# Two attention blocks: unsplit scores, probabilities and values in the first, unsplit weighting of the values in the second

## The chip, the core and the metric

The kernel runs on one core of a Trainium2 chip. A core has a matmul engine (PE, with its weight loads shown as PEld), a vector engine (DVE), an activation engine (ACT), a general engine (POOL) and a queue that issues transfers (SP). They run side by side and wait for each other through semaphores only. The metric is the device time of one execution in microseconds (us); three runs of the kernel before gave 2579.75, 2582.6 and 2584.59.

## The reference

A residual stream `x` of 8 batches x 128 tokens x 512 features goes through four layers, each an attention followed by a feed-forward block, with a layer norm ahead of every block. The change touches two attentions, which both end in `x = x + ...`:

```
# layer 0: 32 query heads and 8 key/value heads of 128, RMS norm on q and k
q = rmsnorm(x @ Wq.T, q_norm_w); k = rmsnorm(ctx @ Wk.T, k_norm_w); v = ctx @ Wv.T
scores = q @ k.T / sqrt(128) + mask
out = softmax(scores) @ v ; out @ Wo.T
# layer 1: 32 query heads and 8 key/value heads of 16
scores = (x @ Wq) @ (ctx @ Wk).T * 16**-0.5
out = softmax(scores) @ (ctx @ Wv) ; out @ Wo
```

All arrays are float32.

## The kernel before

The stages follow each other: norm, attention 0, norm, feed-forward 0, norm, attention 1 and so on. Within a stage each engine has its own list of instructions, written by hand as a function `step` that is called once per unit of work; a list is in order, and an instruction at its head that waits holds up all that is behind it.

**Splitting.** A float32 number is split into a high part (type `F32R`, written by a copy on ACT) and a low part (the rest, written by a subtraction on DVE). `mm3` (lines 55 to 59) then makes a product out of three matmuls: high x high, high x low, low x high. `S.pair` makes the two tiles. A matmul takes a stationary operand (loaded as weights) and a moving one.

**Attention 0** (`attn0_stage`) has 64 units: 8 groups of 4 heads, times 8 batches. In unit u the PE does, in this order: `score(u)`, the projection of k and v for unit u+1, `project_out(u-1)`, half of the projection of q for u+2, `turn_p(u)` (four transposes, line 430), `turn_kq(u+1)`, a quarter of the q projection, `weigh_v(u)`, and the last quarter. Around it, DVE adds the mask to the scores (L625, L628), takes the row maximum (L630), normalises q (L598) and the probabilities (L636), and makes the low parts of v (L603), the turned probabilities (L643), the turned q (L610), the turned k (L613) and the output (L647). ACT makes the exponentials and the high parts. In most units DVE and ACT also split a piece of the next group's weights (L584, L589, L594). A loop of 16 units runs three times; the last 15 units stand behind it.

`score` was made of two matmuls per head: the high part of q against both parts of k side by side (256 columns, L422), and the low part of q against the high part of k (128 columns, L423). The two halves of the result are added by DVE with the mask, in two steps.

**Attention 1** (`attn1_stage`) has 32 steps: 4 chunks of 8 heads, times 8 batches. In a step the PE does `score(b+1)` (two half-arrays of 64 rows), `turn_o(b-1)` (L987), `turn_p(b)` (L969), half of a projection for a later chunk, `project_out(b-1)`, and `weigh_v(b)`: for each of 8 heads, the turned probabilities are loaded as weights and v moves, 32 columns for the high part (both parts of v, L979) and 16 for the low part (L981). DVE copies one half of the result (L1180), adds the other (L1182) and divides by the sum (L1185). The turned probabilities are split by ACT (L1078) and DVE (L1171), each in two halves. In half of the steps ACT and DVE also write masked copies of k (L1055, L1143); ACT does so ahead of the second four exponentials, for which the next step's second score waits.

## Time and profile before

| | |
|---|---|
| median of three runs | 2582.6 us |
| the profiled execution: its own time | 2576.43 us |
| its span (first to last instruction) | 2574.4 us |
| mean granted clock of TensorE | 0.928 |
| attention 0, units | 52 to 680 us of the span |
| attention 1, steps | 990 to 1219 us of the span |

The span is 2.0 us shorter than the time of the same execution. The profile says how long an instruction was busy, and how long its engine stood idle ahead of it and who released it. Matmuls overlap: a matmul's recorded duration runs on past the start of the next one, so the pace of PE is read from start to start, and a wait shorter than the overlap doesn't show as idle time.

### The profile page before, as it was taken

Reading aid. Unit: us, or ns where it says so; the run is one execution under the profiler, and the core shown is the slowest. Engines: PE = TensorE matmul, PEld = TensorE weight load, DVE = VectorE, ACT = ScalarE, POOL = GpSimd, SP = SyncE. Lnnn points to the kernel's source line nnn. Section 1 sums busy time; section 2 is a strip of 40 time slices with the busy share of each in tenths; the row PEclk is TensorE's granted clock in tenths of the full one; section 3 lists DMA queues with packets and bytes.
Section 4 is the critical chain, followed back from the end, with each engine's and each line's share of the span. In section 5 each row is a group of like instructions: output and inputs, shape, how many; then the busy total and the mean of one; then the engine's idle time right before and its main releaser. Section 6 shows DMA issues by size and latency. Waiting matters only on the chain. (4 is left out here: it accounts for less than half of the span.)

```text
span 2574.4 us, 35801 instructions
## 1 busy us (share of the span) xinstructions
PE 2222.9 (86%) x12142; PEld 1854.5 (72%) x12142; DVE 1687.6 (66%) x3392; ACT 1207.1 (47%) x3672; POOL 325.6 (13%) x398
## 2 busy tenths in 40 slices
PE   4999999999699989998799999999999598267842
PEld 4888888888578867776679888888888476156621
DVE  6777777777633455777546646556467688885389
ACT  4665656665422226775144435345354326643343
POOL 1222222222100001000001101011010020010000
PEclk9999999999899998998899999999999799688976
DMA  4100111000011100000110001001000310002000
GB/s 148 42 17 26 42 42 42 17 25 1 25 49 49 49 16 21 13 4 1 43 64 18 33 26 34 18 25 33 17 18 1 107 29 1 0 1 78 23 1 33
DMA packets 25569, 79.40 MB, mean 31 GB/s; under 512 B 3393, under 2 KB 9281, under 8 KB 20033
## 3 DMA queue, kind: packets, MB, share of 16 engines
q1 hardware_dynamic: 25408, 77.31, 8.6%
q8 instruction: 95, 1.56, 0.3%
q14 instruction: 66, 0.53, 0.1%
HBM read 75.20 MB, written 2.10 MB: 30 GB/s over the span
## 5 line engine op out<-in xcount | busy, mean ns | idle before, releaser
L57 PE MATMUL banks<-m_nT_hi,a_w_q_hi 128*128 128x256 f32 x512 | 150.1, 293 | 4.8 <-DVE a_w_q_lo L1747 4.8
L519 ACT ACTIVATE a_probs<-a_probs,a_neg_max 128x128 f32<-128x128 f32 x256 | 99.8, 391 | 103.8 <-DVE a_neg_max L630 103.8
L59 PE MATMUL banks<-m_nT_hi,a_w_q_lo 128*128 128x256 f32 x512 | 144.7, 283 | 0.0
L58 PE MATMUL banks<-m_nT_lo,a_w_q_hi 128*128 128x256 f32 x512 | 144.4, 282 | 0.0
L1640 ACT ACTIVATE a_pT_hi<-banks 128x1024 fp32r<-128x1024 f32 x64 | 65.9, 1029 | 142.5 <-PE banks L1511 142.5
L1732 DVE TENSOR_TENSOR a_pT_lo<-banks,a_pT_hi 128x1024 fp32r<-128x1024 f32 x64 | 78.3, 1223 | 69.0 <-ACT a_pT_hi L1640 69.0
L1612 ACT ACTIVATE a_probs<-banks,a_neg_max 128x256 f32<-128x256 f32 x256 | 117.7, 478 | 9.7 <-DVE a_neg_max L1700 9.6
L57 PE MATMUL banks<-a_w_o_hi,a_oT_hi 128*128 128x512 f32 x288 | 117.1, 407 | 2.3 <-DVE a_oT_lo L647 1.4
L57 PE MATMUL banks<-a_w_q_hi,m_nT_hi 128*128 128x512 f32 x256 | 107.9, 422 | 10.9 <-DVE a_w_q_lo L584 9.5
L58 PE MATMUL banks<-a_w_o_lo,a_oT_hi 128*128 128x512 f32 x288 | 115.7, 402 | 0.0
L59 PE MATMUL banks<-a_w_o_hi,a_oT_lo 128*128 128x512 f32 x288 | 115.4, 401 | 0.0
L1650 ACT ACTIVATE a_oT_hi<-banks 128x512 fp32r<-128x512 f32 x64 | 38.3, 598 | 139.4 <-PE banks L59 139.4
L1530 PE MATMUL banks<-a_w_o_hi,a_oT_hi 128*128 128x512 f32 x256 | 101.7, 397 | 2.1 <-ACT a_oT_hi L1650 2.1
L57 PEld LDWEIGHTS banks<-m_nT_hi,a_w_q_hi 128*128 128x128 f32 x512 | 97.7, 191 | 7.8 <-DVE a_w_q_lo L1747 5.1
L1531 PE MATMUL banks<-a_w_o_lo,a_oT_hi 128*128 128x512 f32 x256 | 101.5, 396 | 0.0
L59 PE MATMUL banks<-a_w_q_hi,m_nT_lo 128*128 128x512 f32 x256 | 101.4, 396 | 0.0
L58 PE MATMUL banks<-a_w_q_lo,m_nT_hi 128*128 128x512 f32 x256 | 101.0, 395 | 0.0
L58 PEld LDWEIGHTS banks<-m_nT_lo,a_w_q_hi 128*128 128x128 f32 x512 | 98.0, 191 | 2.7
L57 PE MATMUL banks<-m_nT_hi,f_w_gu_hi 128*128 128x512 f32 x224 | 89.6, 400 | 10.0 <-DVE f_w_gu_lo L797 10.0
L59 PEld LDWEIGHTS banks<-m_nT_hi,a_w_q_lo 128*128 128x128 f32 x512 | 97.6, 191 | 0.0
L1063 ACT ACTIVATE a_probs<-banks,a_neg_max 128x128 f32<-128x128 f32 x256 | 91.2, 383 | 3.0 <-DVE a_neg_max L1148 3.0
L804 DVE TENSOR_TENSOR f_prod<-f_gated,banks 128x512 f32<-128x512 f32 x28 | 19.3, 688 | 111.5 <-PE banks L59 111.5
(461 smaller groups left out, 7421.0 us busy)
## 6 DMA issues: line engine op xcount, KB each, us to landing
a_raw_q<-in_L_xattn_Wq SPq DMA_DIRECT2D x16, 1024.0 KB, 4.9
a_raw_o<-in_L_xattn_Wo SPq DMA_DIRECT2D x16, 1024.0 KB, 5.0
f_raw_gu<-in_L_ffn_Wgu SPq DMA_DIRECT2D x7, 1024.0 KB, 4.9
a_raw_kv<-in_L_xattn_Wkv SPq DMA_DIRECT2D x12, 512.0 KB, 5.6
f_weights<-in_L_ffn_gate_up SPq DMA_DIRECT2D x22, 256.0 KB, 5.9
f_raw_d<-in_L_ffn_Wd SPq DMA_DIRECT2D x7, 512.0 KB, 3.6
f_weights<-in_L_ffn_down SPq DMA_DIRECT2D x11, 256.0 KB, 3.3
m_x<-in_x SPq DMA_DIRECT2D x1, 2048.0 KB, 8.5
```

Source lines behind the costliest of these rows:

```text
L57: pe.matmul(out, sh, mh, start=first, stop=False)
L58: pe.matmul(out, sh, ml, start=False, stop=False)
L59: return pe.matmul(out, sl, mh, start=False, stop=last)
L519: act.activation(probs[:, h, :], probs[:, h, :], ACT.Exp, bias=neg_max[:, h:h + 1], accum_out=sums[:, h:h + 1]).then_inc(s.exped, 1)
L804: dve.tensor_tensor(prod[:, u % 2, :], gated[:, u % 2, :], U[u % 2], ALU.mult).then_inc(s.multiplied, 1)
L1063: act.activation(probs[:, b % 2, n, :], scores[:, j, h, :], ACT.Exp, bias=neg_max[:, b % 2, n:n + 1], accum_out=sums[:, b % 2, n:n + 1]).t ...
L1530: pe.matmul(Y, oT[0][:, tile_of(h)], w_o[0][:, h], start=h == 0, stop=False)
L1531: pe.matmul(Y, oT[0][:, tile_of(h)], w_o[1][:, h], start=False, stop=False)
L1612: act.activation(probs[:, h, :], scores[:, h, :], ACT.Exp, bias=neg_max[:, h:h + 1], accum_out=sums[:, h:h + 1]).then_inc(s.exped, 1)
L1640: act.activation(pT[0][:], PT, ACT.Copy).then_inc(s.pT_hi, 1)
L1650: act.activation(oT[0][:], O, ACT.Copy).then_inc(s.oT_hi, 1)
L1732: dve.tensor_tensor(pT[1][:], PT, f32(pT[0][:]), ALU.subtract).then_inc(s.pT_split, 1)
```

## The change

In attention 0, k, q, v and the turned probabilities become plain float32 tiles. `score` is one matmul of 128 columns per head, `weigh_v` is one of 512 columns. DVE's subtractions for v, q, k and the probabilities go, and one of the two additions of the mask; the turned k is now scaled by DVE alone (ACT did its high part before). The scores use two banks in turn, so `score` no longer waits until DVE has read the ones before. In attention 1, v and the turned probabilities become plain float32; ACT copies the first four heads of the probabilities and DVE the other four, side by side; DVE's low parts and the adding of the two halves of the output go, so that the division reads the matmul's bank directly.

```diff
@@ attn0: tensor engine
             def score(i, u):
-                pe.wait_ge(s.kT_split, primed(i, UNITS, u + 1))
-                pe.wait_ge(s.qT_split, primed(i, UNITS, u + 1))
-                pe.wait_ge(s.masked, primed(i, UNITS, u))
+                pe.wait_ge(s.kT_copied, primed(i, UNITS, u + 1))
+                pe.wait_ge(s.qT_copied, primed(i, UNITS, u + 1))
                 for h in range(QUAD):
-                    pe.matmul(SCORES[:, h], qT[0][:, h], kT_both[:], start=True, stop=False)
-                    last = pe.matmul(SCORES[:, h, 0], qT[1][:, h], kT[0], start=False, stop=True)
+                    last = pe.matmul(SCORES[:, u % 2, h], qT[:, h], kT[:], start=True, stop=True)
                 last.then_inc(s.scored, 1)
...
-                pe.matmul(B_O[:], v[0][:, u % 2], pT[0][:], start=True, stop=False)
-                pe.matmul(B_O[:], v[1][:, u % 2], pT[0][:], start=False, stop=False)
-                pe.wait_ge(s.pT_split, primed(i, UNITS, u + 1))
-                pe.matmul(B_O[:], v[0][:, u % 2], pT[1][:], start=False, stop=True).then_inc(s.pv_made, 1)
+                pe.matmul(B_O[:], v[:, u % 2], pT[:], start=True, stop=True).then_inc(s.pv_made, 1)
@@ attn0: vector engine
             def read_turned(i, u):
-                dve.wait_ge(s.qT_hi, nth(i, UNITS, u + 1))
-                dve.tensor_tensor(qT[1][:], B_QT.rearrange("p (h t) -> p h t", h=QUAD), f32(qT[0][:]),
-                                  ALU.subtract).then_inc(s.qT_split, 1)
-                dve.wait_ge(s.kT_hi, nth(i, UNITS, u + 1))
-                dve.scalar_tensor_tensor(out=kT[1], in0=B_KT, scalar=kq_w[:], in1=f32(kT[0]),
-                                         op0=ALU.mult, op1=ALU.subtract).then_inc(s.kT_split, 1)
+                dve.wait_ge(s.k_turned, nth(i, UNITS, u + 1))
+                dve.tensor_scalar(kT[:], B_KT, kq_w[:], None, ALU.mult).then_inc(s.kT_copied, 1)
...
-                dve.tensor_tensor(probs[:], SCORES[:, :, 0], mask[:].unsqueeze(1).to_broadcast([P, QUAD, P]),
-                                  ALU.add).then_inc(s.half_masked, 1)
-                dve.wait_ge(s.half_masked, nth(i, UNITS, u + 1))
-                dve.tensor_tensor(probs[:], SCORES[:, :, 1], probs[:], ALU.add).then_inc(s.masked, 1)
+                dve.tensor_tensor(probs[:], SCORES[:, u % 2], mask[:].unsqueeze(1).to_broadcast([P, QUAD, P]),
+                                  ALU.add).then_inc(s.masked, 1)
@@ attn1: tensor engine
-                    first = (c + b // NB) * (4 * HD) + (h // QUAD) * (2 * HD)
-                    pe.matmul(O[:, 2 * h * HD:2 * (h + 1) * HD], pT[0][:, h], v_flat[:, b % NB, bass.ds(first, 2 * HD)],
-                              start=True, stop=False)
-                    last = pe.matmul(O[:, 2 * h * HD:(2 * h + 1) * HD], pT[1][:, h], v_flat[:, b % NB, bass.ds(first, HD)],
-                                     start=False, stop=True)
+                    first = (c + b // NB) * (2 * HD) + (h // QUAD) * HD
+                    last = pe.matmul(O[:, h * HD:(h + 1) * HD], pT[:, h], v[:, b % NB, bass.ds(first, HD)],
+                                     start=True, stop=True)
@@ attn1: activation engine
-                for j in range(2):
-                    act.wait_ge(s.p_turned, nth(c, 2 * NB, 2 * b + j + 1))
-                    act.activation(pT[0][:, QUAD * j:QUAD * (j + 1)], PT[:, j].rearrange("p (h q) -> p h q", q=P),
-                                   ACT.Copy).then_inc(s.pT_hi, 1)
+                act.wait_ge(s.p_turned, nth(c, 2 * NB, 2 * b + 1))
+                act.wait_ge(s.o_made, nth(c, NB, b))
+                act.activation(pT[:, 0:QUAD], PT[:, 0].rearrange("p (h q) -> p h q", q=P),
+                               ACT.Copy).then_inc(s.pT_low_copied, 1)
@@ attn1: vector engine
-                for j in range(2):
-                    dve.wait_ge(s.pT_hi, nth(c, 2 * NB, 2 * b + j + 1))
-                    dve.tensor_tensor(pT[1][:, QUAD * j:QUAD * (j + 1)], PT[:, j].rearrange("p (h q) -> p h q", q=P),
-                                      f32(pT[0][:, QUAD * j:QUAD * (j + 1)]), ALU.subtract).then_inc(s.pT_split, 1)
+                dve.wait_ge(s.p_turned, nth(c, 2 * NB, 2 * b + 2))
+                dve.wait_ge(s.o_made, nth(c, NB, b))
+                dve.tensor_copy(pT[:, QUAD:], PT[:, 1].rearrange("p (h q) -> p h q", q=P)).then_inc(s.pT_high_copied, 1)
...
-                dve.tensor_copy(o_sum[:], o_parts[:, :, 1, :]).then_inc(s.summed, 1)
-                dve.wait_ge(s.summed, nth(c, 2 * NB, 2 * b + 1))
-                dve.tensor_tensor(o_sum[:], o_parts[:, :, 0, :], o_sum[:], ALU.add).then_inc(s.summed, 1)
                 dve.wait_ge(s.inverted, nth(c, NB, b + 1))
-                dve.wait_ge(s.summed, nth(c, 2 * NB, 2 * b + 2))
-                dve.tensor_tensor(o_n[:].rearrange("p (h d) -> p h d", d=HD), o_sum[:],
+                dve.tensor_tensor(o_n[:].rearrange("p (h d) -> p h d", d=HD), O[:, 0:P].rearrange("p (h d) -> p h d", d=HD),
                                   inv_sums[:].unsqueeze(2).to_broadcast([P, HEADS, HD]), ALU.mult).then_inc(s.o_normed, 1)
```

On PE, from the end of one unit of attention 0 (`weigh_v` and the last quarter of the q projection, L57 to L59) into the next unit's `score`; `a_v` is the value tile, `a_pT` the turned probabilities. Before:

```order
L438 MATMUL banks<-a_pT_hi,a_v_hi 128x512
L439 MATMUL banks<-a_pT_hi,a_v_lo 128x512
L441 MATMUL banks<-a_pT_lo,a_v_hi 128x512
L57 MATMUL banks<-a_w_q_hi,m_nT_hi 128x512
L58 MATMUL banks<-a_w_q_lo,m_nT_hi 128x512
L59 MATMUL banks<-a_w_q_hi,m_nT_lo 128x512
L422 MATMUL banks<-a_kT_both,a_qT_hi 128x256
L423 MATMUL banks<-a_kT_both,a_qT_lo 128x128
```

and of the changed kernel:

```order
L434 MATMUL banks<-a_pT,a_v 128x512
L57 MATMUL banks<-a_w_q_hi,m_nT_hi 128x512
L58 MATMUL banks<-a_w_q_lo,m_nT_hi 128x512
L59 MATMUL banks<-a_w_q_hi,m_nT_lo 128x512
L420 MATMUL banks<-a_kT,a_qT 128x128 x4
L57 MATMUL banks<-a_w_kv_hi,c_cT_hi 128x256
```

Three matmuls have become one (L434), and four pairs (L422 and L423, the pair stands once above) have become four single ones (L420); nothing else on PE has moved.

On DVE, the second half of a unit of attention 0, from the normalised probabilities to the low part of the output. Before:

```order
L636 TENSOR_TENSOR a_probs<-a_probs,a_inv_sums 128x512
L603 TENSOR_TENSOR a_v_lo<-banks,a_v_hi 128x128
L606 TENSOR_SCALAR a_k_n<-banks,a_k_rstd 128x128
L619 TENSOR_TENSOR m_x<-m_x,banks 128x512
L643 TENSOR_TENSOR a_pT_lo<-banks,a_pT_hi 128x512
L610 TENSOR_TENSOR a_qT_lo<-banks,a_qT_hi 128x512
L613 SCALAR_TENSOR_TENSOR a_kT_both<-banks,a_kq_w,a_kT_both 128x128
L647 TENSOR_TENSOR a_oT_lo<-banks,a_oT_hi 128x512
```

and of the changed kernel:

```order
L620 TENSOR_TENSOR a_probs<-a_probs,a_inv_sums 128x512
L594 REGISTER_ALU
L596 TENSOR_SCALAR a_k_n<-banks,a_k_rstd 128x128
L605 TENSOR_TENSOR m_x<-m_x,banks 128x512
L600 TENSOR_SCALAR a_kT<-banks,a_kq_w 128x128
L629 TENSOR_TENSOR a_oT_lo<-banks,a_oT_hi 128x512
```

L603, L643 and L610 are gone, and L613 is L600; the order of what is left is the same.

On DVE, the end of a step of attention 1, from the turned output's low part (`a_oT_lo`) to the divided output (`a_o_n`), in a step with masked copies of k. Before:

```order
L1153 TENSOR_TENSOR a_oT_lo<-banks,a_oT_hi 128x128
L1170 REGISTER_ALU
L1171 TENSOR_TENSOR a_pT_lo<-banks,a_pT_hi 128x512
...
L1158 TENSOR_TENSOR m_x<-m_x,banks 128x512
L1177 RECIPROCAL a_inv_sums<-a_sums 128x8
...
L1143 SCALAR_TENSOR_TENSOR a_kM_lo<-a_k_raw,a_head_mask,a_kM_hi 128x512
L1180 COPY a_o_sum<-banks 128x128
L1182 TENSOR_TENSOR a_o_sum<-banks,a_o_sum 128x128
L1185 TENSOR_TENSOR a_o_n<-a_o_sum,a_inv_sums 128x128
```

and of the changed kernel:

```order
L1131 TENSOR_TENSOR a_oT_lo<-banks,a_oT_hi 128x128
L1147 REGISTER_ALU
L1149 COPY a_pT<-banks 128x512
L1135 REGISTER_ALU
L1136 TENSOR_TENSOR m_x<-m_x,banks 128x512
L1154 RECIPROCAL a_inv_sums<-a_sums 128x8
...
L1121 SCALAR_TENSOR_TENSOR a_kM_lo<-a_k_raw,a_head_mask,a_kM_hi 128x512
L1158 TENSOR_TENSOR a_o_n<-banks,a_inv_sums 128x128
```

Two subtractions of 512 columns have become one copy (L1149), and the three instructions on the output one (L1158).

## Rows read from the trace of the kernel before

**Rows 1.** Two stretches by engine: length, busy us (instructions), clock, DMA share, GB/s.
```profile
110.00:680.00 570.00, 557.25 (x3176) 472.62 (x3174) 434.74 (x806) 338.40 (x1361) 137.13 (x226) 0.99 0.08 27
990.00:1219.00 229.00, 212.44 (x1225) 171.97 (x1223) 164.31 (x356) 157.24 (x636) 13.40 (x10) 0.89 0.03 9
```

**Rows 2.** Timeline, attention 0, PE: start, duration, line, operands, count [idle before <-releaser].
```profile
201.16 0.39 PE L438 MATMUL banks<-a_pT_hi,a_v_hi 128*128 128x512 f32 x1
...
201.85 0.40 PE L57 MATMUL banks<-a_w_q_hi,m_nT_hi 128*128 128x512 f32 x1
...
202.56 0.28 PE L422 MATMUL banks<-a_kT_both,a_qT_hi 128*128 128x256 f32 x1
...
203.42 0.34 PE L57 MATMUL banks<-a_w_kv_hi,c_cT_hi 128*128 128x256 f32 x1
```

**Rows 3.** Unsplit float32 matmuls of a later stage: timeline, then durations min/median/max by line.
```profile
2417.80 1.02 PE L2453 MATMUL banks<-a_features,a_pT 128*128 128x512 f32 x2
...
2418.67 1.05 PE L2429 MATMUL banks<-a_kT,a_qT 128*128 128x128 f32 x8
...
L2429 PE MATMUL banks<-a_kT,a_qT x64: 272/275/377, 2412.7 to 2425.0; 128*128 128x128 f32 x64
```

**Rows 4.** PE's transposes of the probabilities (L430), by line, then single units.
```profile
L430 PE MATMUL banks<-m_ident,a_probs x256: 270/272/329, 52.2 to 678.6; 128*128 128x128 f32 x128
...
130.67 0.60 PE L430 MATMUL banks<-m_ident,a_probs 128*128 128x128 f32 x4
...
140.79 0.66 PE L430 MATMUL banks<-m_ident,a_probs 128*128 128x128 f32 x4 [0.36 <-DVE a_probs L636]
...
199.48 0.60 PE L430 MATMUL banks<-m_ident,a_probs 128*128 128x128 f32 x4
...
209.01 0.60 PE L430 MATMUL banks<-m_ident,a_probs 128*128 128x128 f32 x4
...
224.67 0.60 PE L430 MATMUL banks<-m_ident,a_probs 128*128 128x128 f32 x4
...
370.93 0.60 PE L430 MATMUL banks<-m_ident,a_probs 128*128 128x128 f32 x4
...
385.13 0.60 PE L430 MATMUL banks<-m_ident,a_probs 128*128 128x128 f32 x4
```

**Rows 5.** Timeline, attention 0, DVE from the scores to the normalised probabilities.
```profile
203.62 0.69 DVE L625 TENSOR_TENSOR a_probs<-banks,a_mask 128x512 f32<-128x512 f32 x1 [0.24 <-PE banks L423]
...
204.34 0.69 DVE L628 TENSOR_TENSOR a_probs<-banks,a_probs 128x512 f32<-128x512 f32 x1
...
207.69 0.69 DVE L636 TENSOR_TENSOR a_probs<-a_probs,a_inv_sums 128x512 f32<-128x512 f32 x1
```

**Rows 6.** Timeline, attention 1, PE in one step, and a later step's second score.
```profile
1097.05 0.33 PE L987 MATMUL banks<-m_ident,a_o_n 128*128 128x128 f32 x1 [0.21 <-DVE a_o_n L1185]
...
1099.95 0.40 PE L59 MATMUL banks<-a_w_o_hi,a_oT_lo 128*128 128x512 f32 x1
...
1100.50 0.28 PE L979 MATMUL banks<-a_v,a_pT_hi 128*128 x1
...
1102.38 0.51 PE L57 MATMUL banks<-a_kM_hi,a_qT_hi 64*128 64x512 f32 x2
...
1103.55 0.33 PE L987 MATMUL banks<-m_ident,a_o_n 128*128 128x128 f32 x1 [0.21 <-DVE a_o_n L1185]
...
1025.38 0.50 PE L57 MATMUL banks<-a_kM_hi,a_qT_hi 64*128 64x512 f32 x1 [0.25 <-ACT a_probs L1063]
```

**Rows 7.** The same step on DVE, and PE's turning of the output (L987) over the stage.
```profile
1099.67 1.29 DVE L1171 TENSOR_TENSOR a_pT_lo<-banks,a_pT_hi 128x512 fp32r<-128x512 f32 x2 [1.27 <-ACT a_pT_hi L1078]
...
1102.48 0.29 DVE L1180 COPY a_o_sum<-banks 128x128 f32<-128x128 f32 x1 [0.82 <-PE banks L981]
...
1103.21 0.29 DVE L1185 TENSOR_TENSOR a_o_n<-a_o_sum,a_inv_sums 128x128 f32<-128x128 f32 x1
...
L987 PE MATMUL banks<-m_ident,a_o_n x32: 327/330/477, 996.8 to 1218.3; 128*128 128x128 f32 x32
```

More of the change, by code:

```diff
@@ L333, in attn0_stage @@
         q_n = S.sb("q_n", [P, QUAD, HD])
-        kT_both = S.sb("kT_both", [P, 2, P], F32R)
-        kT = kT_both[:, 0], kT_both[:, 1]
-        qT = S.pair("qT", [P, QUAD, P])
-        v = S.pair("v", [P, 2, HD])
+        kT = S.sb("kT", [P, P])
+        qT = S.sb("qT", [P, QUAD, P])
+        v = S.sb("v", [P, 2, HD])
         probs = S.sb("probs", [P, QUAD, P])
@@ L523, in step @@
                 act.wait_ge(s.p_turned, nth(i, UNITS, u + 1))
-                act.activation(pT[0][:], B_PT[:], ACT.Copy).then_inc(s.pT_hi, 1)
+                act.activation(pT[:], B_PT[:], ACT.Copy).then_inc(s.pT_copied, 1)
                 if units_from(i, u) > 1:
@@ L871, in attn1_stage @@
         inv_sums = S.sb("inv_sums", [P, HEADS])
-        pT = S.pair("pT", [P, HEADS, P])
-        o_sum = S.sb("o_sum", [P, HEADS, HD])
+        pT = S.sb("pT", [P, HEADS, P])
         o_n = S.sb("o_n", [P, P])
@@ L1023, in _ @@
             score(0, 0)
-            pe.wait_ge(s.v_split, 2)
+            pe.wait_ge(s.v_copied, 2)
             step(0, 0, first=True)
@@ L1101, in _ @@
                 act.wait_ge(s.v_turned, half + 1)
-                act.activation(v[:, 4 * half:4 * half + 4, :, 0, :],
-                               TURNED_V[:, half, :].rearrange("p (b h d) -> p b h d", b=4, d=HD),
-                               ACT.Copy).then_inc(s.v_val_hi, 1)
+                act.activation(v[:, 4 * half:4 * half + 4, :], TURNED_V[:, half, :].rearrange("p (b n) -> p b n", b=4),
+                               ACT.Copy).then_inc(s.v_copied, 1)
             exps(0, 0, 0)
@@ L1192, in _ @@
             lo_q(0, 0)
-            for half in range(2):
-                dve.wait_ge(s.v_val_hi, half + 1)
-                tiles = slice(4 * half, 4 * half + 4)
-                dve.tensor_tensor(v[:, tiles, :, 1, :],
-                                  TURNED_V[:, half, :].rearrange("p (b h d) -> p b h d", b=4, d=HD),
-                                  f32(v[:, tiles, :, 0, :]), ALU.subtract).then_inc(s.v_split, 1)
             row_max(0, 0, 0)
```

62 lines of the change are left out of this document (28 added, 34 removed).

## The prediction

> **What bounds the kernel now.** I read the busy time of each engine by stretch first, then the timeline of PE from start to start in both attentions, then the other engines only where PE had to wait. In attention 0 PE is the bound: in 570 us it is busy for 557, at a clock of 0.99 (the full level, 2.4 GHz), while DVE has 435 and ACT 338 [rows 1]. So a microsecond less on DVE is worth nothing there, except where PE is waiting for DVE. In attention 1 PE is busy for 212 of 229 us, at a clock of 0.89; DVE and ACT have 164 and 157, so waits go back and forth more, and some of the stretch runs at the half level, 1.2 GHz [rows 1].
>
> How much PE waits in attention 0 is read from its own pace, since recorded durations overlap the next start. The transposes of the probabilities come once per unit. Between two units without delay they are 9.53 us apart (199.48 to 209.01), and in the slowest ordinary unit 10.12 (130.67 to 140.79), where PE is released by DVE's normalised probabilities, L636 [rows 4]. The first unit starts its transposes at 52.2 and the last at 678.2 (four of them, the last of which starts at 678.6), so 63 intervals take 626.0 us, and 63 x 9.53 would be 600.4. The surplus is 25.6 us. Two intervals hold a jump of the loop: 209.01 to 224.67 and 370.93 to 385.13, with 6.1 and 4.7 us over 9.53 [rows 4]. What is left, 14.8 us, is PE waiting for DVE, mostly in units where DVE and ACT also split weights. In an ordinary unit L636 ends at 208.38 and PE needs it at 209.01, so the slack is 0.63 [rows 4, 5].
>
> **The change part by part. Attention 0, PE's own work.** The trace has unsplit float32 matmuls in a later stage. L2429 is 8 batches x 4 chunks = 32 matmuls in the code and 64 in the trace, so one unsplit matmul is two instructions [rows 3]. Eight of 128 columns take 1.05 us, of which the last lasts 0.275, so one comes every (1.05 - 0.275) / 7 = 0.111 us, with its load. Two of 512 columns take from 2417.80 to the next group's start at 2418.67: 0.87 us for one unsplit matmul [rows 3]. Against this:
> - `weigh_v` before: three split matmuls, from 201.16 to 201.85 = 0.69 us [rows 2]. Now 0.87: +0.18.
> - `score` before: from 202.56 to 203.42 = 0.86 us [rows 2]. Now 4 x 2 x 0.111 = 0.89: +0.03.
>
> Together +0.21 us per unit, x 64 = +13.4 us, all on the engine that is the bound.
>
> **Attention 0, what PE waited for.** From the scores to the normalised probabilities DVE loses one of its steps: L628 starts 0.72 us behind L625, and without it the chain is 0.72 shorter [rows 5]. The largest delay of an ordinary unit is 10.12 - 9.53 = 0.59 [rows 4], so it fits in. DVE's other subtractions (probabilities, q, v) also go, which lets it take the weights earlier, and the copy of k that it gains is 128 columns against two subtractions of 512. In the other direction the output comes later: `weigh_v` ends 0.18 later, and DVE's last subtraction with it. But PE also reaches the transposes 0.21 later, so nothing is lost. I take all 14.8 us as gone. What is late next is PE itself. If half of the waits stayed, 7.4 us would be kept. The jumps (10.8 us) I leave as they are. The last two units have less PE work around them and are chains of waits; there I count the 0.72 twice: -1.4 us. Attention 0: +13.4 - 14.8 - 1.4 = -2.8 us, between +4.6 (half of the waits stay) and -5.
>
> ACT's copy of q and DVE's copy of k now stand ahead of `score` each by one hop instead of two; both ended well ahead of it, so that is worth nothing. The two score banks take away a wait that PE didn't feel (L628 ends at 205.0, and the next `score` comes 9.53 after 202.56).
>
> **Attention 1, PE's own work.** Weighting loads 16 tiles of weights per step: from 1100.50 to 1102.38, 1.88 us or 0.118 each, whatever the columns (32 or 16) behind them [rows 6]. Now it is 8 unsplit matmuls, again 16 loads, at 0.111 by the nearest row, with 16 columns behind each. I count 0. Bounds: 16 x (0.111 - 0.118) = -0.1 us per step, and by the row of L2429's durations, were loads not to overlap at all, 16 x (0.275 - 0.118) = +2.5; nothing in [rows 3] looks like the second.
>
> The Trainium skill, "TensorE: Matmul & The Clock Gate", section "Weight-path perf modes", says that weights are loaded by a faster path when the tile is full and the type is not FP32. By that rule the split type could have loaded faster than the unsplit one, and this change would pay for it 16 times a step. The trace does not bear it out: 0.118 for a split load and 0.111 for an unsplit one.
>
> **Attention 1, waits.** In a plain step PE starts `weigh_v` at 1100.50. The matmul ahead started at 1099.95, and one of 512 columns takes 0.23 (0.69 / 3), so it waited 0.32 us, for DVE's low part, which itself follows ACT's copy [rows 2, 6, 7]. Now DVE and ACT copy side by side: both are done before PE is through with the projection. Then the output: L1180 starts at 1102.48, L1185 at 1103.21, and PE is released at 1103.55, after 0.21 us of recorded idle time [rows 6, 7]. Without L1180 and L1182 the chain is 0.73 us shorter, and the wait goes. Together 0.32 + 0.21 = 0.53 per plain step, half of the 32. In the other half ACT is the late one: it makes masked copies of k before its second exponentials, and the second score waits for these (1025.38) [rows 6]. ACT has one copy of 512 less per step. Its cost is half of what two take; DVE's pair, which follows it at the same pace, takes 1.29, so about 0.6. I take 0.5 for these steps as well, since the shorter output chain is theirs too. The sum is 16 x 0.53 + 16 x 0.5 = -16.5 us. Bounds: only the plain steps gain, -8.5; or all steps come down from their mean, (1218.3 - 996.8) / 31 = 7.15, to 6.50 - 0.53 = 5.97 [rows 6, 7], which is 32 x 1.18 = -38. That would need PE at the full clock throughout. At 0.89 the half level holds 22% of 229 = 50 us; a quarter of that more or less moves the time by about 6 us either way, and I count 0.
>
> Ahead of the steps DVE's two subtractions for v go; PE is then waiting for exponentials anyway: 0.
>
> **The sum.** Against the profiled execution's own 2576.4 us (span 2574.4): -2.8 - 16.5 = -19.3, so 2557.1. The median of the runs lies 6.2 above that execution; with it, 2563 us.
>
> **Rivals.**
> 1. *A drain at each change of type.* Split and unsplit matmuls stand side by side now, four changes per unit in attention 0 and two per step in attention 1. If PE had to finish one kind before it starts the other, each change would cost what a matmul's record lasts beyond the next start: 0.39 - 0.23 = 0.16 [rows 2]. That is 320 x 0.16 = +51 us, and 2614. From 0.06 per change on the kernel is slower. Against it: the transposes, unsplit too, stand between split matmuls, and a unit with nine of them still takes 9.53. No row shows the very change. Chance 0.08.
> 2. *Unsplit loads are slow.* The rule of the Trainium skill above would have it so. If each unsplit load took twice the 0.118 of a split one, attention 1 pays 1.88 x 32 = +60 us: 2623. [Rows 3] speak against it. Chance 0.02.
> 3. *PE's passes count, DVE's waits stay.* In attention 0 the extra 13.4 us are certain, the waits are not. If half stay there (+7.4) and only the plain steps of attention 1 gain (+8.0), the time is 2563 + 15.4 = 2578. Nothing but the length of DVE's list speaks for it. Chance 0.12.
> 4. *ACT binds half of attention 1*: only the plain steps gain, attention 0 as forecast: 2563 + 8 = 2571. Chance 0.18.
> 5. *Fewer waits also lift the clock* in attention 1: 6 to 15 us more than forecast, 2548 to 2557. PE fell to the half level in stretches where it waited; whether it fell because of that no row tells. Chance 0.15.
>
> **How the numbers follow.** The forecast, 2563, has the remaining 0.45 (2557 to 2569). This kernel's measurements tell no change from about 0.2%, 5.2 us: faster means under 2577.4, slower over 2587.8. The forecast and rivals 4 and 5 are faster, as is a third of rival 3: 0.82. The rest of rival 3 is within 0.2%: 0.08. Rivals 1 and 2 are slower: 0.10. For 8 in 10 the range goes from 2545, into rival 5, to 2580, which takes in rivals 3 and 4 and leaves out 1 and 2.
>
> **What would show it.** In the changed kernel's profile: each score's matmuls twice per head at 0.11, `weigh_v` of attention 0 at 0.87 from start to start, ordinary units of attention 0 at 9.7 us with hardly any spread and hardly a wait for the normalised probabilities; in attention 1 plain steps of 6.0, 16 loads per step at 0.11 to 0.12, PE without waits for the turned probabilities and the divided output. I am wrong if units of attention 0 go to 10 us or more (rival 1), if the loads are over 0.12 (rival 2), if the wide spread of units stays (rival 3), or if steps with masked copies stay as long as they are (rival 4).

## The result, and the profile after

The changed kernel takes 2542.69 us (median of 4 runs, 2541.70 to 2544.85) against 2581.80 for the kernel before on the same chip (4 runs, 2579.75 to 2584.59): 39 us less, a ratio of 0.9849, 95% interval 0.9832 to 0.9866. Forecast were 2563 us and a range from 2545, so the sign was right, the gain was twice the forecast, and the time lies 2.3 us below the range. The profiled execution went from 2576.4 to 2541.70 us, 34.7 less (span 2574.4 to 2539.7).

The busy time by stretch comes first, as in [rows 1]: attention 0 from behind its first units to its last transposes, and the 31 steps of attention 1. Columns are the length, then PE, its weight loads, DVE, ACT, POOL with their instructions, the clock, DMA.

```profile
110.00:667.00 557.00, 551.80 (x3119) 459.89 (x3117) 317.33 (x576) 322.41 (x1302) 136.72 (x226) 1.00 0.08 28
984.90:1183.10 198.20, 192.60 (x1200) 162.06 (x1198) 125.69 (x255) 137.86 (x590) 12.21 (x9) 0.93 0.04 10
```

The same stretches of the kernel before, for the subtraction:

```profile
110.00:678.00 568.00, 556.17 (x3170) 471.91 (x3168) 432.82 (x803) 337.80 (x1360) 137.13 (x226) 0.99 0.08 27
996.80:1218.30 221.50, 205.98 (x1198) 167.01 (x1198) 159.79 (x348) 152.16 (x621) 12.12 (x9) 0.90 0.03 9
```

DVE has 115 us less to do in attention 0, and that alone is worth little: PE is busy for 556 of 568 us before and for 552 of 557 after. In attention 1 PE's idle time falls from 15.5 to 5.6 us, and its clock rises from 0.90 to 0.93.

PE in one ordinary unit of attention 0, from the timeline (start, duration, line, operands, count); it answers to [rows 2]:

```profile
222.63 1.02 PE L434 MATMUL banks<-a_pT,a_v 128*128 128x512 f32 x2
...
224.19 1.05 PE L420 MATMUL banks<-a_kT,a_qT 128*128 128x128 f32 x8
225.00 0.36 PE L57 MATMUL banks<-a_w_kv_hi,c_cT_hi 128*128 128x256 f32 x1
```

Between L434 and L420 stand three split matmuls of 0.23, so the unsplit weighting takes 224.19 - 222.63 - 0.69 = 0.87 us, as forecast (before: 0.69). The scores take 225.00 - 224.19 = 0.81 (before: 0.86; forecast: 0.89). From unit to unit, as in [rows 4]:

```profile
L426 PE MATMUL banks<-m_ident,a_probs x256: 270/272/328, 53.6 to 667.0; 128*128 128x128 f32 x128
...
199.47 0.60 PE L426 MATMUL banks<-m_ident,a_probs 128*128 128x128 f32 x4
209.16 0.60 PE L426 MATMUL banks<-m_ident,a_probs 128*128 128x128 f32 x4
220.95 0.60 PE L426 MATMUL banks<-m_ident,a_probs 128*128 128x128 f32 x4
...
366.53 0.60 PE L426 MATMUL banks<-m_ident,a_probs 128*128 128x128 f32 x4
378.40 0.60 PE L426 MATMUL banks<-m_ident,a_probs 128*128 128x128 f32 x4
```

Ordinary units are 9.69 apart with hardly any spread (five take some 9.87, the first 9.80), where before they went from 9.52 to 10.12, the first to 10.37. The two intervals with a jump of the loop are 11.79 and 11.87; before they were 15.66 and 14.20. All 63 intervals take 613.0 us instead of 626.0.

A plain step of attention 1, first PE, then ACT's and DVE's copies and DVE's output; it answers to [rows 6, 7]:

```profile
1130.81 0.40 PE L59 MATMUL banks<-a_w_o_hi,a_oT_lo 128*128 128x512 f32 x1
1131.05 1.88 PE L960 MATMUL banks<-a_v,a_pT 128*128 x16
1132.86 0.50 PE L57 MATMUL banks<-a_kM_hi,a_qT_hi 64*128 64x512 f32 x2
...
1133.76 0.33 PE L966 MATMUL banks<-m_ident,a_o_n 128*128 128x128 f32 x1
...
1130.12 0.61 ACT L1057 ACTIVATE a_pT<-banks 128x512 f32<-128x512 f32 x1
...
1129.41 0.68 DVE L1149 COPY a_pT<-banks 128x512 f32<-128x512 f32 x1
...
1132.97 0.29 DVE L1158 TENSOR_TENSOR a_o_n<-banks,a_inv_sums 128x128 f32<-128x128 f32 x1 [0.92 <-PE banks L960]
...
L966 PE MATMUL banks<-m_ident,a_o_n x32: 327/330/477, 984.9 to 1183.1; 128*128 128x128 f32 x32
```

Both copies are done (1130.73 and 1130.09) before PE needs them at 1131.05, one matmul of 0.23 behind 1130.81, so that wait is gone. The 16 loads take 1.81 here, 0.113 each, and 1.78 in most steps (1119.41 to 1121.19, say). Split loads kept the same pace in those steps of the kernel before in which PE had not waited ahead of them (here 1.77 us, 0.111 each; 1.88 where it had waited, [rows 6]):

```profile
1079.63 0.40 PE L59 MATMUL banks<-a_w_o_hi,a_oT_lo 128*128 128x512 f32 x1
1079.87 0.18 PE L979 MATMUL banks<-a_v,a_pT_hi 128*128 x1
...
1081.64 0.50 PE L57 MATMUL banks<-a_kM_hi,a_qT_hi 64*128 64x512 f32 x1
```

The divided output is done at 1133.26 and PE comes for it at 1133.76: no wait. The 31 steps went from 221.5 to 198.2 us.

Beside attention, the program is as it was: the stretch between the two attentions and all that follows attention 1 differ by under 1 us, and the first unit comes 1.4 us later.

### The profile page after: what moved, and what is told of

Its sections match the earlier page's. It is cut to its first block and busy times, and to the rows that moved or that the text cites. A ratio compares the mean times of both kernels' runs of the same rounds, so it can differ in the third digit from the quotient of the medians.

```text
span 2539.7 us, 35298 instructions
## 1 busy us (share of the span) xinstructions
PE 2207.4 (87%) x12078; PEld 1838.7 (72%) x12078; DVE 1519.6 (60%) x3038; ACT 1174.5 (46%) x3576; POOL 325.1 (13%) x398
## 5 line engine op out<-in xcount | busy, mean ns | idle before, releaser
L57 PE MATMUL banks<-m_nT_hi,a_w_q_hi 128*128 128x256 f32 x512 | 149.5, 292 | 5.0 <-DVE a_w_q_lo L1714 4.8
L59 PE MATMUL banks<-m_nT_hi,a_w_q_lo 128*128 128x256 f32 x512 | 144.1, 282 | 0.0
L57 PE MATMUL banks<-a_w_q_hi,m_nT_hi 128*128 128x512 f32 x256 | 133.4, 521 | 10.9 <-DVE a_w_q_lo L576 9.4
L57 PE MATMUL banks<-a_w_o_hi,a_oT_hi 128*128 128x512 f32 x288 | 114.7, 398 | 3.0 <-DVE a_oT_lo L1131 1.5
L59 PE MATMUL banks<-a_w_o_hi,a_oT_lo 128*128 128x512 f32 x288 | 115.0, 399 | 0.0
L629 DVE TENSOR_TENSOR a_oT_lo<-banks,a_oT_hi 128x512 fp32r<-128x512 f32 x64 | 44.3, 692 | 116.7 <-ACT a_oT_hi L521 116.7
L57 PEld LDWEIGHTS banks<-m_nT_hi,a_w_q_hi 128*128 128x128 f32 x512 | 97.1, 190 | 8.1 <-DVE a_w_q_lo L1714 5.1
L59 PE MATMUL banks<-a_w_q_hi,m_nT_lo 128*128 128x512 f32 x256 | 102.1, 399 | 0.0
L517 ACT ACTIVATE a_pT<-banks 128x512 f32<-128x512 f32 x64 | 38.2, 597 | 131.3 <-PE banks L426 131.3
L57 PE MATMUL banks<-m_nT_hi,f_w_gu_hi 128*128 128x512 f32 x224 | 89.6, 400 | 9.8 <-DVE f_w_gu_lo L779 9.8
L59 PEld LDWEIGHTS banks<-m_nT_hi,a_w_q_lo 128*128 128x128 f32 x512 | 96.9, 189 | 0.0
```

Source lines behind the costliest of these rows:

```text
L57: pe.matmul(out, sh, mh, start=first, stop=False)
L59: return pe.matmul(out, sl, mh, start=False, stop=last)
L517: act.activation(pT[:], B_PT[:], ACT.Copy).then_inc(s.pT_copied, 1)
L629: dve.tensor_tensor(oT[1][:], B_O.rearrange("p (h t) -> p h t", h=QUAD), f32(oT[0][:]), ALU.subtract).then_inc(s.oT_split, 1)
```

## Two places that the forecast had left out

**The jump of the loop.** Timeline of the kernel before at the first jump: the last work of the loop's body, the first behind the jump, the first behind the second jump, and DVE's low part, the last thing PE waits for in the body ahead of the first.

```profile
211.15 0.39 PE L441 MATMUL banks<-a_pT_lo,a_v_hi 128*128 128x512 f32 x1
...
211.84 0.40 PE L59 MATMUL banks<-a_w_q_hi,m_nT_lo 128*128 128x512 f32 x1
215.18 0.58 PE L422 MATMUL banks<-a_kT_both,a_qT_hi 128*128 128x256 f32 x1 [2.94 <-issue]
...
376.99 0.38 PE L422 MATMUL banks<-a_kT_both,a_qT_hi 128*128 128x256 f32 x1 [2.81 <-issue]
...
210.27 0.69 DVE L643 TENSOR_TENSOR a_pT_lo<-banks,a_pT_hi 128x512 fp32r<-128x512 f32 x1 [0.23 <-ACT a_pT_hi L524]
```

The same place in the changed kernel, where the last thing that PE waits for in the body is ACT's copy:

```profile
212.16 0.40 PE L59 MATMUL banks<-a_w_q_hi,m_nT_lo 128*128 128x512 f32 x1
214.42 1.13 PE L420 MATMUL banks<-a_kT,a_qT 128*128 128x128 f32 x8 [1.86 <-issue]
...
371.89 1.13 PE L420 MATMUL banks<-a_kT,a_qT 128*128 128x128 f32 x8 [1.96 <-issue]
...
209.79 0.60 ACT L517 ACTIVATE a_pT<-banks 128x512 f32<-128x512 f32 x1 [2.49 <-PE banks L426]
```

From the end of the awaited instruction to PE's first instruction behind the jump there are 215.18 - 210.96 = 4.22 and 214.42 - 210.39 = 4.03 us. What differs is the work that PE had queued behind that wait: before it ended 1.28 us later (212.24), now 2.17 us later (212.56). So the idle time is 2.94 before and 1.86 now. The profile puts it down to no other engine ("issue"). At both of these jumps a transfer on an instruction queue begins some 1.2 us behind that release, in the slice from 212.0 before and from 211.5 after, while PE is still at its queued work. Slices of both, with DMA share and GB/s at the end, and the queues from 211 to 216 in the kernel before (transfers, MB, share):

```profile
212.00:212.20 0.20, 0.20 (x2) 0.00 (x0) 0.00 (x0) 0.20 (x2) 0.00 (x0) 1.00 0.38 82
```

```profile
211.50:211.70 0.20, 0.20 (x2) 0.00 (x0) 0.00 (x0) 0.00 (x0) 0.00 (x0) 1.00 0.35 82
```

```profile
q8 instruction: 2, 0.03, 2.9%
q14 instruction: 1, 0.01, 0.5%
```

PE goes on about 3 us after the transfer begins. The Trainium skill, "Runtime: NRT & Kernel Launch", section "Instruction fetch mechanics", says that a branch to code outside the loaded pages forces a DMA fetch before the engine can go on, which is one reason why kernels prefer to be unrolled. The trace agrees, with those 3 us.

In the kernel before PE also fell from 2.4 to 1.2 GHz behind the jump (granted clock 0.50 in the first of these two slices, the third column from the end), in the changed one it didn't (1.00):

```profile
216.00:218.00 2.00, 2.00 (x11) 2.00 (x11) 0.79 (x2) 0.00 (x0) 0.00 (x0) 0.50 0.01 4
```

```profile
216.00:218.00 2.00, 2.00 (x15) 1.78 (x14) 1.56 (x3) 0.68 (x3) 0.28 (x1) 1.00 0.01 4
```

**The half clock level in attention 1.** Summed over sixty slices of the 31 steps, as twice (1 - granted clock) times the length, PE spends 44.0 of 221.5 us at the half level before, and 28.0 of 198.2 after; work done at 1.2 GHz takes twice its time, so 16.0 us less are worth 8.0. PE's idle time gives another 15.5 - 5.6 = 9.9. The rest of the 23.3 us, 5.4, is PE's busy time counted at the full level (184.0 to 178.6): in 22 of the steps before, the weighting took 0.10 us longer because PE had waited ahead of it, which is 2.2 of it; the remainder is not resolved.

## The experiments

The ratios are to the kernel before on the same chip, with their 95% intervals. Half level and idle time are PE's in the 31 steps of attention 1, from the profiled execution.

**One attention at a time.** `e1_attn0_only` and `e2_attn1_only` are the kernel before with one of the two changed functions.

```diff
# e1, in attn0_stage, with all that belongs to it (attn1_stage as before):
-                pe.matmul(B_O[:], v[0][:, u % 2], pT[0][:], start=True, stop=False)
...
+                pe.matmul(B_O[:], v[:, u % 2], pT[:], start=True, stop=True).then_inc(s.pv_made, 1)
# e2, in attn1_stage, with all that belongs to it (attn0_stage as before):
-                    pe.matmul(O[:, 2 * h * HD:2 * (h + 1) * HD], pT[0][:, h], v_flat[:, b % NB, bass.ds(first, 2 * HD)],
...
+                    last = pe.matmul(O[:, h * HD:(h + 1) * HD], pT[:, h], v[:, b % NB, bass.ds(first, HD)],
...
```

> The kernel before with the change in attention 0 alone. Theory A (the two parts are independent, and each brings what the two traces show): 63 intervals of attention 0 take 613 us as in the changed kernel, 31 steps of attention 1 take 221.5 as before, the profiled execution falls by 12, and the median of the runs by 12 (0.9953). Theory B (part of what attention 0 gains is only there because attention 1 changed): less than 8 us. By the prediction's own sum it would be 3 us (0.999).

> The kernel before with the change in attention 1 alone. Theory A (independent parts): 31 steps of attention 1 take 198 us instead of 221.5, attention 0 stays at 626, the median falls by 23 (0.991), and the stretch at the half clock level is about 28 us of the 198, as in the changed kernel, instead of 44. Theory B (the higher clock in attention 1 comes from the lighter work ahead of it): the waits go (15 us), the half level stays at about 44 us, and the median falls by 15 (0.994). The prediction's sum has 16.5.

Measured: 0.995 (0.9933 to 0.9966) and 0.9903 (0.9885 to 0.9921), 11.4 and 22.6 us on that chip. Their product is 0.9853, the changed kernel's ratio 0.9849: the parts add up. In e1 the 63 intervals take 613.3 us, as in the changed kernel. Attention 1 is unchanged there, and yet its steps took 228.6 us and not 221.5, with 61.7 us at the half level: the old attention 1 scatters from execution to execution. In e2 the steps take 200.8 us with 33.5 at the half level, below both profiles of the old attention 1 (44.0 and 61.7), so the higher clock comes with attention 1's own change, not from what stands ahead of it. Theory A held for both.

**Which half of attention 0.** `e3_split_weigh` puts the split weighting back, `e4_split_score` the split scores; the rest is the changed kernel.

```diff
# e3, in weigh_v (with VectorE's low parts of v and pT, and their waits):
-pe.matmul(B_O[:], v[:, u % 2], pT[:], start=True, stop=True).then_inc(s.pv_made, 1)
+pe.matmul(B_O[:], v[0][:, u % 2], pT[0][:], start=True, stop=False)
+pe.matmul(B_O[:], v[1][:, u % 2], pT[0][:], start=False, stop=False)
+pe.wait_ge(s.pT_split, primed(i, UNITS, u + 1))
+pe.matmul(B_O[:], v[0][:, u % 2], pT[1][:], start=False, stop=True).then_inc(s.pv_made, 1)
# e4, in score (with the split copies of q and k and the mask in two steps):
-last = pe.matmul(SCORES[:, u % 2, h], qT[:, h], kT[:], start=True, stop=True)
+pe.matmul(SCORES[:, h], qT[0][:, h], kT_both[:], start=True, stop=False)
+last = pe.matmul(SCORES[:, h, 0], qT[1][:, h], kT[0], start=False, stop=True)
```

> The changed kernel with the weighting of the values in attention 0 split again (three matmuls, low parts by VectorE); scores stay unsplit. Ordinary units 9.53 us instead of 9.69: 59 x -0.16 = -9.4 us. Theory A (the idle time at a jump of the loop is counted from the last wait that PE's sequencer has to pass, here again VectorE's low part of the probabilities): both jumps are back at about 2.9 us idle with the half clock level after it, +3.1 each, and with the last two units +1.5 the time is about 1 us from the changed kernel's (2541 to 2544). Theory B (the jump's idle time got shorter for another reason): jumps stay at 1.9 us, and the time is 8 us less, 2535. If VectorE's waits of 14.8 us come back as well, 2550 or more.

> The changed kernel with the scores in attention 0 split again (two score halves, mask in two steps); the weighting stays unsplit. Ordinary units 9.66 to 9.7 us. Theory A (the last wait ahead of the jump is ScalarE's copy of the turned probabilities): the jumps stay at 1.9 us idle without the half level. VectorE's chain from the scores to the probabilities is 0.72 longer again, so a part of the 14.8 us of waits comes back: 2543 to 2550. Theory B (the score banks, no longer double, or the first instruction after the jump set the idle time): jumps at 2.9 us again, 2550 to 2556.

Measured: e3 0.9837 (0.982 to 0.9855), e4 0.994 (0.9924 to 0.9956), slower than either theory had it. In e3 ordinary units are 9.52 to 9.56 with the same lack of spread, so VectorE's waits did not come back with the low parts of the values. In e4 the unit without a wait is 9.75, and the spread is back, up to 10.32: without jumps and tail its 59 intervals take 587.7 us, 59 x 9.75 are 575.3, so 12.4 us of waits. VectorE's chain from the scores on is what had made PE wait, not the length of its list: from 110 to 650 us VectorE is busy for 412 us in the kernel before, 367 in e4 and 355 in e3, and of these two only e4 has the waits. The edit of e4 also brings back the low parts of q and k and the single set of score banks; its trace has PE idle at the transposes of the probabilities (19 places, released by the normalised probabilities), a little at the transpose of k, and at the scores behind the jumps only. So the unsplit scores brought more than all of attention 0's gain (19.0 us of the 63 intervals in e3, 13.0 in the changed kernel), and the unsplit weighting costs 9.69 - 9.55 = 0.14 us per unit. All 63 intervals of e3 take 607.0 us, 6.0 less than in the changed kernel: -9.3 in the units, +2.6 in the jumps, where 6.2 were expected, and +0.7 in the last two.

The jumps: in e3 VectorE's low part is the last wait again and the idle time is back at 2.81 and 2.58 us; in e4 it is ScalarE's copy, and the first idle time is 1.75 (the second 2.02). Timelines of e3, then of e4:

```profile
212.75 1.13 PE L421 MATMUL banks<-a_kT,a_qT 128*128 128x128 f32 x8 [2.81 <-issue]
```

```profile
218.00 0.38 PE L422 MATMUL banks<-a_kT_both,a_qT_hi 128*128 128x256 f32 x1 [1.75 <-issue]
```

For the idle time theory A holds. For the clock it doesn't hold strictly: behind 2.81 us PE stayed at 2.4 GHz, and behind 1.75 us it fell for some 3 us (slices right behind the jump, of e3 and of e4):

```profile
214.00:216.00 2.00, 2.00 (x16) 1.86 (x15) 1.90 (x3) 0.63 (x3) 0.00 (x0) 1.00 0.01 4
```

```profile
220.00:222.00 2.00, 2.00 (x10) 1.90 (x9) 1.87 (x3) 0.66 (x3) 0.00 (x0) 0.50 0.01 4
```

These two are the exceptions. Thirteen profiles have the loop, with two jumps each. At the six jumps with 2.57 to 2.94 us of idle time (before, e2, e3) the clock fell at five; at the twenty with 1.65 to 2.21 us it fell at one. So the idle time doesn't settle the clock, but goes with it; why the two exceptions came out the other way stays open.

**The jump itself.** `e5_filler` gives PE useless work behind its last wait, in the kernel before; `e6_unrolled` is e3 without the loop.

```diff
# e5:
                     project_q(i, u + 2, (3,))
+                if u == UNITS:
+                    for _ in range(10):
+                        pe.transpose(B_PT[:, 0:P], M.ident[:], M.ident[:])
# e6, on top of e3:
-            with engine.Fori(0, GROUPS // 2 - 1) as i:
+            for i in range(GROUPS // 2 - 1):
```

> The kernel before with ten useless transposes (0.108 us each, 1.08 together) as the last work of the loop body of attention 0, ahead of the jump. Theory A (PE's sequencer runs ahead; from the release of its last wait, here VectorE's low half of the probabilities, to the first instruction after the jump there are 3.8 to 4.4 us, whatever PE has queued behind that wait): the idle time at both jumps falls from 2.6 to 2.9 us to 1.5 to 1.9, and the intervals with a jump don't get longer by the filler; at the jump where the clock then stays at the full level the interval is 12.8 instead of 14 to 15.7. Time: 0 to 5 us less. Theory B (the idle time begins when PE has done its last instruction): idle time as before, intervals 1.1 longer, time 2 us more.

> The kernel with split weighting and unsplit scores in attention 0 (e3_split_weigh), and its loop there written out, so that no engine jumps. Theory A: the two intervals with a jump (12.6 and 13.7 us) become ordinary ones of 9.55: 7 us less than e3_split_weigh (ratio to before 0.981, about 2529 on the first chip). Theory B (the stall is the fetch of instructions, and code that is written out has it in other places): the surplus of 7 us comes back spread over the units, no gain.

Measured: e5 0.9996 (0.9985 to 1.0006), e6 0.9793 (0.978 to 0.9805). Timeline of e5 at the first jump: the filler, the first instruction behind it, the last awaited.

```profile
212.17 1.25 PE L471 MATMUL banks<-m_ident 128*128 128x128 f32 x10
215.18 0.38 PE L422 MATMUL banks<-a_kT_both,a_qT_hi 128*128 128x256 f32 x1 [1.75 <-issue]
...
210.37 0.69 DVE L646 TENSOR_TENSOR a_pT_lo<-banks,a_pT_hi 128x512 fp32r<-128x512 f32 x1 [0.27 <-ACT a_pT_hi L527]
```

PE goes on at the same 215.18 as in the kernel before, with 1.1 us more work done: 4.12 us behind the last wait. The clock stayed at 2.4 GHz at both jumps, with the split weighting of the kernel before and a shorter idle time, and the intervals are 12.63 and 12.83, shorter than those of that kernel, though more is done in them. The whole time, -4 to +2 us by its interval, hardly tells the theories apart; the trace does. Over nine kernels (before, changed, e1 to e5, e7, e8), two jumps in each, the time from the last wait to the restart was 3.84 to 4.37 us, with 1.3 to 2.4 us of work queued.

In e6 all intervals but the last two are 9.52 to 9.68: the code written out shows no such stall. Its 63 intervals take 600.0 us against e3's 607.0, the 7 us that were expected.

**The two waits of attention 1.** `e7_o_hops` puts VectorE's three steps behind the weighting back, `e8_pT_serial` the copies one after the other; both compute the same values.

```diff
# e7:
+dve.tensor_copy(o_sum[:], o_made).then_inc(s.summed, 1)
+dve.wait_ge(s.summed, nth(c, 2 * NB, 2 * b + 1))
+dve.tensor_tensor(o_sum[:], o_made, o_sum[:], ALU.max).then_inc(s.summed, 1)
...
+dve.wait_ge(s.summed, nth(c, 2 * NB, 2 * b + 2))
-dve.tensor_tensor(o_n..., O[:, 0:P]..., inv_sums..., ALU.mult)
+dve.tensor_tensor(o_n..., o_sum[:], inv_sums..., ALU.mult)
# e8: ScalarE copies both halves, and VectorE copies each again behind it
+for j in range(2):
+    dve.wait_ge(s.pT_hi, nth(c, 2 * NB, 2 * b + j + 1))
+    dve.tensor_copy(pT[:, QUAD * j:QUAD * (j + 1)], PT[:, j]...).then_inc(pT_copied[j], 1)
```

> The changed kernel with VectorE's three-step chain behind the weighting put back in attention 1 (a copy, an elementwise maximum with itself in place of the sum, then the division): the chain is 0.73 us longer, as in the kernel before. Theory A (waits add up): plain steps of 6.1 us instead of 5.82, 0.27 in each of 32 steps, +8 us; PE's half clock level as in the changed kernel (about 28 us). Theory B (waits of PE call up the half level): the half level goes to 40 us and more, and the steps with it; +12 to +16 us.

> The changed kernel with the turned probabilities of attention 1 taken one after the other again: ScalarE copies both halves, and VectorE copies each again behind it, as its low parts came in the kernel before. Theory A: plain steps of 6.1 to 6.2 us instead of 5.82 (0.32 of wait), and in the steps where ScalarE makes masked copies of k its second copy (about 0.6) comes on top: +10 to +16 us. Theory B (waits of PE call up the half level): half level of 40 us and more, +18 to +24 us. By the prediction's rival on ScalarE only the plain steps change: +5.

Measured: e7 0.9908 (0.9895 to 0.9921), e8 0.9956 (0.9939 to 0.9973). The 31 steps, e7 and then e8 (columns as in the first fence):

```profile
984.60:1199.50 214.90, 200.48 (x1201) 167.70 (x1199) 142.60 (x317) 137.58 (x590) 12.04 (x9) 0.90 0.03 9
```

```profile
983.70:1210.60 226.90, 217.02 (x1201) 177.48 (x1199) 144.39 (x286) 152.76 (x621) 11.75 (x9) 0.83 0.03 9
```

In e7 plain steps are 6.09, 0.27 more, as both theories had it. But the steps together take 16.7 us more than in the changed kernel, not 8, with 44.2 us at the half level instead of 28.0; that is theory B. In e8 it is 28.7 us more, above either theory, with 76.8 at the half level; no step keeps 5.8 (the shortest takes 6.05). So each of the two waits is dear, and in this execution the clock alone accounts for 24 of the 28.7 us. Four of e8's six runs, the profiled one among them, took 2570 to 2573 us and two 2563, so this profile shows the upper end.

**What goes with the half level.** `e9_o_hops_filler` is e7 with useless work on PE where it waited, `e13_dve_off_chain` has e7's added VectorE work away from the chain, `e14_pool_hop` a longer chain without VectorE.

```diff
# e9, on top of e7, in turn_o:
+for _ in range(3):
+    pe.transpose(PT[:, 1, 0:P], M.ident[:], M.ident[:])
 pe.wait_ge(s.o_normed, nth(c, NB, b + 1))
# e13, ahead of the reciprocal:
+dve.tensor_copy(o_sum[:], M.ident[:]).then_inc(s.summed, 1)
...
+dve.tensor_tensor(o_sum[:], M.ident[:], o_sum[:], ALU.max).then_inc(s.summed, 1)
# e14, on GpSimd; the transpose of the output also waits for it:
+pool.wait_ge(s.o_normed, nth(c, NB, b + 1))
+pool.tensor_tensor(hop[:], M.eps[:, 0:1], M.eps[:, 0:1], ALU.add).then_inc(s.hopped, 1)
```

> The kernel e7_o_hops with three useless transposes (0.32 us) on PE ahead of the transpose of the output in each step of attention 1, so that PE works where it waited for VectorE's longer chain. Theory A (PE's repeated idle time is what goes with the half clock level): idle time of PE in the 31 steps falls from 14.4 us to about 5, the half level from 44 us to 28 to 34, and the steps together from 214.8 to 207 to 211, less although PE has 10 us more to do. Theory B (VectorE's added work, or chance, is behind the half level): half level stays at 44 us, and the steps take 214 to 218.

> The changed kernel with two more VectorE instructions per step of attention 1 (a copy and a maximum of 128 columns, useless), placed ahead of the reciprocal, where VectorE has time: VectorE's work is that of e7_o_hops, PE's chain is that of the changed kernel. Theory B1 (VectorE's added work goes with the half clock level): half level 41 us and more in the 31 steps, as in e7_o_hops. Theory B2 (the longer chain between weighting and output, so what PE finds when it comes there): half level 23 to 34 us, steps 196 to 202 us, 0.985 of before.

> The changed kernel in which the transpose of the output also waits for one small GpSimd instruction that follows the divided output in each step of attention 1: PE's chain is longer by some 0.4 us or more, VectorE's work is as in the changed kernel. Theory B1 (VectorE's added work): half level stays at 23 to 34 us, and the steps only grow by the wait, 0.1 to 0.4 each, so 202 to 211 us. Theory B2 (the longer chain): half level 41 us and more, steps of 212 to 220 us.

Measured: e9 0.9931 (0.9917 to 0.9944), e13 0.9864 (0.9848 to 0.9881), e14 0.9851 (0.9835 to 0.9868). The 31 steps of e9 and of e13:

```profile
980.70:1198.70 218.00, 209.61 (x1293) 175.79 (x1292) 143.05 (x317) 136.81 (x590) 12.29 (x9) 0.91 0.03 9
```

```profile
984.60:1186.40 201.80, 193.27 (x1200) 161.95 (x1198) 139.64 (x317) 138.16 (x590) 11.76 (x9) 0.93 0.03 10
```

e13 has e7's VectorE work (139.6 us against 142.6) and 28.7 us at the half level, like the changed kernel, as theory B2 had it: VectorE's work as such is not what calls it up. e9 took PE's idle time from 14.4 to 8.4 us, and the half level hardly moved (44.2 to 40.9): PE's idle time alone isn't it either, as far as this goes: not all of it was filled, and it is one profile each. e14 missed its aim: GpSimd's 0.19 us fitted into the slack, plain steps stayed at 5.82, and so it says nothing on a chain that is really late; it counts with the changed kernel's chain (half level 18.1 us).

What stands is a separation without its cause: in the ten profiles in which PE doesn't wait for the longer chain (the changed kernel twice, e2, e3, e4, e6, e11, e12, e13, e14) the half level holds 18 to 34 us, in the six in which it does (before, e1 and e5 with the old attention 1, e7, e8, e9) 41 to 77. No profile lies between, but the second group holds only four different versions of attention 1, and no run separates the length of the wait from the place where it falls.

**The changed kernel without its loop, and the best version.** On one chip: the changed kernel again, the same with the loop of attention 0 written out (the edit of e6), and e6 again.

> The changed kernel once more, to be compared on one chip with the next two. 0.985 of before.

> The changed kernel with the loop of attention 0 written out and nothing else. Both intervals with a jump go from 11.8 to 9.69: -4.3 us against the changed kernel on the same chip (0.9833 of before). If what the jumps cost is independent of the rest, the remainder to e6_unrolled is 59 x 0.15 = 9 us of split weighting.

> The kernel e6_unrolled once more beside the changed kernel on one chip: 15 us less than the changed kernel (9 from the split weighting, 4 from the jumps, 1 to 2 from chance in the clock), 0.979 of before.

Measured: 2541.45 us (0.9854, 0.9839 to 0.9869), 2535.95 (0.9837, 0.9824 to 0.9851) and 2525.99 (0.9797, 0.9783 to 0.981). Writing the loop out brings 5.5 us, split weighting another 10.0; of these, 3.5 and 8.7 stand in the 63 intervals of the profiled executions, the rest is in attention 1's clock and the scatter of the runs. That version, unsplit scores, split weighting and no loop in attention 0 with attention 1 as changed, beats both kernels: 52.7 us under the kernel before, 15.5 under the changed one.

## Why the prediction was right in sign and wrong in size

The forecast lay some 20 us too high. Three of its steps make up most of that: "The jumps (10.8 us) I leave as they are" (6.6 us), the clock of attention 1, of which it says "I count 0" (8.0), and the 6.2 us carried over from the profiled execution to the median (5.2). By its own terms, in the profiled executions:

| term | forecast | measured |
|---|---|---|
| attention 0, 59 ordinary intervals | -2.4 | -3.5 (576.5 to 572.9) |
| two intervals with a jump | +0.4 | -6.2 (29.86 to 23.66) |
| last two intervals | -1.0 | -3.2 (19.64 to 16.41) |
| attention 1, 31 steps | -16.5 | -23.4 (221.6 to 198.2) |
| all else | +0.2 | +1.6 |
| sum, profiled execution | -19.3 | -34.7 |
| from the profiled execution to the median | +6.2 | +1.0 |

**Ordinary units: right.** Weighting +0.18 as read from the later stage. The scores came out at -0.05 and not +0.03. Of the 14.8 us of waits 0.6 belonged to the last two intervals; of the other 14.2 all but 1.2 went. The slowest ordinary interval was the first, 10.37, and not 10.12, so the 0.72 did not quite cover its delay. e4 shows that the scores' chain was their cause, which the forecast had argued from 0.72 against 0.59. Units of 9.7 without spread were named as the sign.

**Jumps: the mechanism that failed.** They were taken for a fixed price. Their idle time is what is left of some 4.1 us after the work that PE has queued behind its last wait. The change moved that wait from VectorE's low part, behind two of three weighting matmuls, to ScalarE's earlier copy, ahead of the whole weighting, so that 0.89 us more work stands behind it (1.28 to 2.17). That is 1.9 of the 6.2 us (the two idle times together fell from 5.75 to 3.82). The row on which this could have been read, the idle time put down to "issue" and not to an engine, stood in the trace before. The other part, some 4.6 us (less 0.3 by which both intervals' own work grew), is in the main the clock, which fell behind both jumps before and behind neither after. A shorter idle time goes with that (one fall at twenty jumps against five at six), but e3 and e4 show that it doesn't settle the single case, so in size this part was luck.

**The last two units: mis-sized.** Two times 0.72 was counted, but PE waited there in three places, for the low part of the probabilities and that of k as well. The kernel before:

```profile
667.88 0.66 PE L430 MATMUL banks<-m_ident,a_probs 128*128 128x128 f32 x4 [0.67 <-DVE a_probs L636]
...
670.86 0.50 PE L441 MATMUL banks<-a_pT_lo,a_v_hi 128*128 128x512 f32 x1 [0.88 <-DVE a_pT_lo L643]
671.72 0.39 PE L422 MATMUL banks<-a_kT_both,a_qT_hi 128*128 128x256 f32 x1 [0.36 <-DVE a_kT_both L613]
```

**Attention 1: the mechanism right, the clock left at 0.** Plain steps fell by 0.68 (6.50 to 5.82) where 0.53 was forecast: 0.32 for the probabilities as read, 0.27 for the output instead of 0.21, and 0.10 in the weighting itself (1.88 to 1.78), which the forecast had as an end of its range only. It put that down to the type of the loads, from a step in which PE had waited; in the steps without that wait split loads come every 0.111 us too, so the 0.10 goes with the wait, and split and unsplit loads don't differ. Idle time and work together gave 15.3 us against the 16.5 forecast; the clock gave the 8.0 that rival 5 had priced at 6 to 15 with a chance of 0.15 (in these two executions; the old attention 1 holds 44 or 62 us at the half level, the new one 23 to 34 with its code unchanged). e7 and e8 show that the two belong together: a wait put back costs its own time and about as much again (e7), or far more (e8), in clock. Why is open. Rival 5 should have been part of the forecast: the old steps' half level was in [rows 1], and work was being taken out of exactly the chain that PE stood behind.

**The other rivals.** No drain at a change of type: with four changes a unit, units are flat at 9.69. No slow unsplit loads: 0.111 to 0.113 us each. VectorE's waits didn't stay, and ScalarE doesn't bind half of attention 1; steps with masked copies fell as well.

**The median.** 6.2 us were added because the profiled execution of the kernel before lay that much under its median. It was no overhead but, by the scatter of the runs, a draw: runs of that kernel lie between 2573.7 and 2586.4 on one chip, since its attention 1 spends 44 us at the half level in one execution and, as e1 shows of the same code, 62 in another. The changed kernel's runs lie within 3.2 us, and 1.0 from its profile.

## What to carry to other kernels

Where PE jumps back in a loop, look at what it last waits for in the body and how much work is queued behind: in these runs a wait that was released earlier, or work moved behind it, shortened the stall about one for one, and writing the loop out removed it. Before swapping three split matmuls for one unsplit, price the passes (0.69 against 0.87 us for 512 columns here) apart from what it saves other engines; the two halves of one change can have opposite signs, and the best version keeps only one. An offset between one profiled execution and a median is not to be carried to another kernel where the clock differs between executions.

## What the hardware showed that was not expected

- From the last wait in a loop's body to PE's first instruction behind the jump there were 3.8 to 4.4 us in nine kernels, with an instruction transfer that began some 3 us ahead of the restart.
- The clock behind such a stall goes with its length, but isn't settled by it: it fell at five of six jumps with 2.57 to 2.94 us of idle time and at one of twenty with 1.65 to 2.21.
- Split and unsplit weights load at the same pace, 0.111 us for each tile, where PE hasn't waited just ahead of them.
- Six profiles in which PE waited for the longer chain in attention 1 spent 41 to 77 us at the half level, ten in which it didn't 18 to 34. VectorE's added work is ruled out as the cause (28.7 us); filling part of PE's waits did not help (40.9). What it is stays open.
